# Two dense edge matrices of a graph network, built two chunk groups at a time

## The chip, the cores and the metric

The kernel runs on one core of one Trainium2 chip. The metric is the device time of one execution in microseconds. Before the change the median of three runs is 4106.67 us (4102.92 to 4108.06).

## The reference, cut to what matters

Four graph layers over N = 3125 nodes and E = 100000 edges sorted by their target, D = 128 features; after each layer comes x + layer(x), normalized over the features.

```python
# layer 0: weighted sum over edges, then one product
support = x @ weight
out0 = segment_sum(edge_weight[:, None] * support[src], dst) + bias
# layer 1: a product for each of 8 relations, gathered by (src, type), added by dst
H = einsum('nd,rhd->nrh', x, W)
out1 = zeros.at[dst].add(H[src, edge_type] + b[edge_type])
# layer 2: mean over neighbours, twice
h_neigh = segment_sum(h[src], dst) / max(deg, 1)
h = h @ W_self + h_neigh @ W_neigh + b
# layer 3: attention over neighbours, 4 heads
```

The sums of layers 0 and 2 go by dense matrices that the kernel builds once: for layer 0 the sum of the edge weights of each (source, target) pair, for layer 2 the number of edges of each pair. Layer 1 and layer 3 gather rows by edge.

## The kernel before, in words

Nodes lie in NB = 25 blocks of 128. Edges lie in chunks of 128; QD = 8 targets make a group of columns, and a window is WK = 2 chunks that fall into one such group. There are WN = 792 windows, and each yields a tile of 128 x CW (CW = 200) of a dense matrix: for each of its two chunks TensorE multiplies a one-hot matrix of 128 x 128 by one of 128 x 200 and adds the two products in PSUM. VectorE's flush then writes the tile to a staging slot, adding the last slot times a keep factor (1 where the window goes on with the group of the one before, else 0), and SP stores the slot at the window's place in DRAM. The places are read from `place_row` into registers at the start of each turn of SP's loop (L421).

The weight loop (layer 0, f32) has 66 turns of WSTEP = 12 windows. For window w: VectorE makes the first one-hot with the weights, `hot_key[.., 0]` (L855), and the first cell one-hot, `key_cell[.., 0]` (L856), both for the window after next, and flushes window w (`flush_weights`, L862). POOL makes the second weighted one-hot (L556). ScalarE makes the second cell one-hot in two steps, Abs of the distance (L641) and Relu of one minus it (L644). TensorE multiplies (`weigh_window`, L1374, four instructions a window) into one of four banks. The one-hots have HOTS = 3 slots, the staging WSLOTS = 4. Before each Abs, ScalarE waits for its own last Relu (`cell_hot`), before each Relu for its own Abs (`cell_off`) and for a free slot (`weights_summed`). After it the matrix is read back and multiplied with the nodes, and the rest of layer 0 follows.

The count loop (bf16, entries 0 and 1) has 44 turns of 18 windows and runs inside the aggregation of layer 1. The aggregation takes edges in steps of 128 and halves of 8 steps: POOL gathers the 8 row blocks of a half from `rel_tab` (L566), two halves in turn, VectorE prepares the one-hots of a half (`prepare_half`, four instructions, L845), TensorE loads eight block numbers into registers and multiplies one step after the other into the block's place in PSUM (L1278, two instructions a step). POOL gathers the next half into a buffer once `half_done` tells that it was multiplied. A turn has two such halves, and after each step TensorE takes a window (`between`, `count_window`, L1300, two instructions), after the last step two. The other seven PSUM banks hold the sums of layer 1, so all windows use the one bank `aux`: `count_window` waits until the window before is flushed (`counts_flushed`), and the flush (`flush_counts`, L899) waits for the products (`counts_added`) and for its staging slot to be stored (`counts_stored`, CSLOTS = 3). For a window VectorE makes `hot_lo[.., 0]` (L890) and two `hot_node` (L892), ScalarE `hot_lo[.., 1]` in two steps, Abs (L665) and Relu (L668). VectorE prepares a half before windows 3 and 12 of a turn. SP stores each staging slot (L455).

Both loops are written out by hand for each engine, and semaphores alone tie the engines together.

## Time and profile before

| | |
|---|---|
| median of 3 runs | 4106.67 us |
| profiled execution | 4109.05 us |
| its span, first to last instruction | 4107.2 us |
| mean granted TensorE clock | 0.733 of full speed |
| busy: TensorE, VectorE, ScalarE, POOL | 2878.1, 2974.2, 1574.6, 2328.1 us |

No engine is busy for more than 72% of the span. The kernel is a row of stages with different limits, so the shares of the whole say little; a stage is read by its stretch, and within a stretch by the order in which the engines wait for one another.

### The profile page before, as it was taken

Reading aid. Unit: us, or ns where it says so; the run is one execution under the profiler, and the core shown is the slowest. Engines: PE = TensorE matmul, PEld = TensorE weight load, DVE = VectorE, ACT = ScalarE, POOL = GpSimd, SP = SyncE. Lnnn points to the kernel's source line nnn. Section 1 sums busy time; section 2 is a strip of 40 time slices with the busy share of each in tenths; the row PEclk is TensorE's granted clock in tenths of the full one; section 3 lists DMA queues with packets and bytes.
Section 4 is the critical chain, followed back from the end, with each engine's and each line's share of the span. In section 5 each row is a group of like instructions: output and inputs, shape, how many; then the busy total and the mean of one; then the engine's idle time right before and its main releaser. Section 6 shows DMA issues by size and latency. Waiting matters only on the chain.

```text
span 4107.2 us, 76850 instructions
## 1 busy us (share of the span) xinstructions
PE 2878.1 (70%) x13590; PEld 2162.0 (53%) x13591; DVE 2974.2 (72%) x8766; ACT 1574.6 (38%) x3618; POOL 2328.1 (57%) x2461
## 2 busy tenths in 40 slices
PE   0888888888965666666666653979578760678775
PEld 0555555554434444444444443868467750577774
DVE  6788888886054777777777755940599971799988
ACT  0788888884012555555555531010100000222221
POOL 2677777774017666665666661000277777777774
PEclk9999999999985555555555556979676755677776
DMA  5222222225632333333333332737277763466663
GB/s 113 78 94 94 93 95 94 94 94 214 245 132 69 112 113 113 112 112 112 113 112 112 112 96 109 279 130 277 61 239 239 239 215 124 144 196 192 193 192 111
DMA packets 363616, 582.09 MB, mean 142 GB/s; under 512 B 63089, under 2 KB 285967, under 8 KB 357233
## 3 DMA queue, kind: packets, MB, share of 16 engines
q1 hardware_dynamic: 297736, 443.21, 31.8%
q0 software_dynamic: 53680, 109.61, 10.5%
q10 hardware_dynamic: 12144, 28.65, 1.9%
q8 instruction: 21, 0.34, 0.0%
q14 instruction: 35, 0.28, 0.0%
HBM read 368.84 MB, written 212.39 MB: 142 GB/s over the span
## 4 chain that ended last, share of the span: by engine, by line
POOL 22%; PE 19%; ACT 19%; DVE 18%; issue 17%; DVEq 2%; DMA 2%; ACTq 1%; SPq 1%; POOLq 0%
POOL arena L572 18%; ACT arena L644 9%; ACT arena L641 9%; PE aux L1300 7%; DVE arena L899 6%; DVE T L1040 3%; PE acc L1389 3%; PE acc L1364 3%; POOL arena L566 3%; PE acc L1278 2%; PE acc L1351 1%; DVE arena L892 1%; DMA count_tab<-arena 1%; DVEq L899 1%; ACTq L641 1%
## 5 line engine op out<-in xcount | busy, mean ns | idle before, releaser
L572 POOL DMA_INDIRECT arena<-key_tab,idx_src x808 | 820.8, 1016 | 718.3 <-DMA key_tab<-Y 459.3
L566 POOL DMA_INDIRECT arena<-rel_tab,idx_rel x806 | 788.9, 979 | 722.3 <-PE acc L1278 260.3
L1374 PE MATMUL acc<-arena 128*128 128x200 f32 x3168 | 751.8, 359 | 115.4 <-ACT arena L644 3.4
L556 POOL TENSOR_SCALAR arena<-T,arena 128x128 f32<-128x128 f32 x792 | 673.0, 850 | 222.6 <-PE acc L1374 189.7
L1374 PEld LDWEIGHTS acc<-arena 128*128 128x128 f32 x3168 | 509.3, 190 | 358.0 <-ACT arena L644 357.9
L1278 PE MATMUL acc<-arena 128*128 128x128 f32 x1612 | 536.1, 448 | 157.9 <-DMA arena<-rel_tab,idx_rel 78.6
L1300 PE MATMUL aux<-arena 128*128 128x200 bf16 x1584 | 393.4, 351 | 320.1 <-DVE arena L899 318.4
L1278 PEld LDWEIGHTS acc<-arena 128*128 128x128 f32 x1612 | 425.8, 331 | 205.2 <-issue 195.6
L899 DVE SCALAR_TENSOR_TENSOR arena<-arena,src_block,aux 128x200 f32<-128x200 f32 x792 | 333.5, 421 | 257.9 <-PE aux L1300 229.1
L668 ACT ACTIVATE arena<-arena,ones 128x128 bf16<-128x128 bf16 x792 | 317.8, 401 | 393.8 <-PE aux L1300 368.2
L862 DVE SCALAR_TENSOR_TENSOR arena<-arena,src_block,acc 128x200 f32<-128x200 f32 x792 | 334.5, 422 | 108.0 <-PE acc L1374 79.0
L641 ACT ACTIVATE arena<-T,arena 128x200 f32<-128x200 f32 x792 | 365.7, 462 | 106.7
L1300 PEld LDWEIGHTS aux<-arena 128*128 128x128 bf16 x1584 | 122.9, 109 | 520.3 <-ACT arena L668 366.4
L644 ACT ACTIVATE arena<-arena,ones 128x200 f32<-128x200 f32 x792 | 365.8, 462 | 25.7
L1431 PE MATMUL acc<-s_src,arena 128*128 128x100 f32 x1612 | 306.4, 368 | 95.6 <-DVE arena L1090 90.8
L892 DVE TENSOR_SCALAR arena<-cell_no,arena 128x200 bf16<-128x200 f16 x1588 | 359.9, 272 | 0.0
L665 ACT ACTIVATE arena<-cell_no,arena 128x128 bf16<-128x128 f16 x792 | 317.9, 401 | 106.7
L1431 PEld LDWEIGHTS acc<-s_src,arena 128*128 128x128 f32 x1612 | 284.4, 274 | 117.4 <-DVE arena L1090 117.4
L1476 PE MATMUL acc<-arena 128*128 128x128 f32 x1616 | 312.0, 371 | 31.3 <-DVE arena L1192 28.9
L1476 PEld LDWEIGHTS acc<-arena 128*128 128x128 f32 x1616 | 288.2, 276 | 40.4 <-issue 37.3
L855 DVE TENSOR_SCALAR arena<-T,arena 128x128 f32<-128x128 f32 x794 | 271.3, 342 | 13.8 <-issue 13.8
L856 DVE TENSOR_SCALAR arena<-T,arena 128x200 f32<-128x200 f32 x794 | 270.4, 341 | 0.0
(287 smaller groups left out, 3331.3 us busy)
## 6 DMA issues: line engine op xcount, KB each, us to landing
weight_tab<-arena SPq DMA_DIRECT2D x792, 100.0 KB, 1.7
count_tab<-arena SPq DMA_DIRECT2D x792, 100.0 KB
arena<-count_tab SPq DMA_DIRECT2D x24, 3200.0 KB, 10.4
arena<-rel_rows SPq DMA_DIRECT2D x101, 512.0 KB
arena<-lo_rows SPq DMA_DIRECT2D x100, 512.0 KB, 4.5
arena<-weight_tab SPq DMA_DIRECT2D x24, 1600.0 KB, 7.6
stash<-arena ACTq DMA_DIRECT2D x50, 512.0 KB
T<-stash SPq DMA_DIRECT2D x50, 512.0 KB, 3.7
```

The source lines that it names most:

```text
L556: nc.gpsimd.tensor_scalar(hot_key[:, w % HOTS, 1, :], cell_no[:, 0:P], key_col[:, 1, w:w + 1], weight_col[:, 1, w:w + 1], ALU.is_equal, AL ...
L566: nc.gpsimd.indirect_dma_start(rows[:, it % 2, k, :], None, rel_tab.rearrange("n (r f) -> (n r) f", r=R), bass.IndirectOffsetOnAxis(ap=idx ...
L572: nc.gpsimd.indirect_dma_start(rows[:, p, k, :], None, key_tab, bass.IndirectOffsetOnAxis(ap=idx_src[:, t:t + 1], axis=0)).then_inc(gather ...
L641: nc.scalar.activation(off_cell[:, i % 2, :], cell_no[:], ACT.Abs, bias=cell_col[:, 1, ds(j * WSTEP + i, 1)]).then_inc(cell_off, 1)
L644: nc.scalar.activation(key_cell[:, i % HOTS, 1, :], off_cell[:, i % 2, :], ACT.Relu, bias=ones[:, 0:1], scale=-1.0).then_inc(cell_hot, 1)
L892: last = V.tensor_scalar(hot_node[:, u, k, :], cell_no16[:], node_col[:, k, ds(w, 1)], None, ALU.is_equal)
L899: V.scalar_tensor_tensor(count_stage[:, u, :], count_stage[:, (u - 1) % CSLOTS, :], keep_row[:, ds(w, 1)], aux[:, 0:CW], ALU.mult, ALU.add ...
L1278: last = M.matmul(acc[:, ds(blk[k] * D, D)], onehot[:, p, k, :], rows[:, p, k, :], start=False, stop=True, skip_group_check=True)
L1300: last = M.matmul(aux[:, 0:CW], hot_lo[:, i % HOTS, k, :], hot_node[:, i % HOTS, k, :], start=k == 0, stop=k == WK - 1)
L1374: last = M.matmul(acc[:, i % WSLOTS * 512:i % WSLOTS * 512 + CW], hot_key[:, i % HOTS, k, :], key_cell[:, i % HOTS, k, :], start=k == 0, s ...
L1431: last = M.matmul(acc[:, col:col + NB * H], onehot_t[:, p, k * P:(k + 1) * P], s_src[:].rearrange("p b h -> p (b h)"), start=True, stop=True)
L1476: M.matmul(acc[:, ds(blk[k] * D, D)], onehot[:, p, k, :], msg[:, p, k, :], start=False, stop=True, skip_group_check=True)
```

## The change

Both loops handle windows in pairs. In the weight loop ScalarE makes two Abs (of the next pair, into three slots of two) and one Relu over 400 elements, whose waits are for its own work of a pair earlier; the one-hots have HOTS = 4 slots; VectorE takes over the second weighted one-hot of every fourth window from POOL. In the count loop the two windows of a pair lie in the two halves of the bank `aux`: TensorE issues four products and raises one semaphore, VectorE flushes twice; the one-hots have PAIRS = 3 slots of two windows, the staging CSLOTS = 6 slots in three pairs; ScalarE makes three of the four `hot_lo` of a pair (three Abs and one Relu over 384 elements), VectorE one and four `hot_node`. VectorE prepares a half before pairs 2 and 6, TensorE takes a pair after every second step and one more at the end of a turn. The sign of the cell and place columns for ScalarE moves from the columns to the instruction's scale, which takes two small instructions away from VectorE, and two semaphores are merged into others. The diff, cut to its core:

```diff
-HOTS = 3
+HOTS = 4
+PAIRS = 3
-CSLOTS = 3
+CSLOTS = 6
...
             for w in range(WN):
-                pool.wait_ge(weights_summed, w + 1)
-                nc.gpsimd.tensor_scalar(hot_key[:, w % HOTS, 1, :], ...).then_inc(second_key_hot, 1)
+                if w % 4 < 3:
+                    pool.wait_ge(weights_summed, w + 1)
+                    nc.gpsimd.tensor_scalar(hot_key[:, w % HOTS, 1, :], ...).then_inc(second_key_hot, 1)
...
+            def cells_apart(w, s_):
+                for v in range(2):
+                    last = nc.scalar.activation(off_cell[:, s_, v, :], cell_no[:], ACT.Abs, bias=cell_col[:, 1, ds(w + v, 1)], scale=-1.0)
+                last.then_inc(cell_off, 1)
+            cells_apart(0, 0)
             with act.Fori(0, WN // WSTEP) as j:
-                for i in range(WSTEP):
-                    act.wait_ge(cell_hot, j * WSTEP + (i + 1))
-                    nc.scalar.activation(off_cell[:, i % 2, :], cell_no[:], ACT.Abs, bias=cell_col[:, 1, ds(j * WSTEP + i, 1)]).then_inc(cell_off, 1)
-                    act.wait_ge(cell_off, j * WSTEP + (i + 1))
-                    act.wait_ge(weights_summed, j * WSTEP + (i + 1))
-                    nc.scalar.activation(key_cell[:, i % HOTS, 1, :], off_cell[:, i % 2, :], ACT.Relu, ...).then_inc(cell_hot, 1)
+                for i in range(0, WSTEP, 2):
+                    act.wait_ge(cell_hot, j * (WSTEP // 2) + (i // 2 + 1))
+                    cells_apart(j * WSTEP + (i + 2), (i // 2 + 1) % PAIRS)
+                    act.wait_ge(cell_off, j * (WSTEP // 2) + (i // 2 + 1))
+                    act.wait_ge(weights_summed, j * WSTEP + (i + 2))
+                    nc.scalar.activation(key_cell[:, i % HOTS:i % HOTS + 2, 1, :], off_cell[:, i // 2 % PAIRS], ACT.Relu, ...).then_inc(cell_hot, 1)
...
+            def places_apart(w, s_):
+                for v in range(1, 2 * WK):
+                    last = nc.scalar.activation(off_lo[:, s_, v - 1, :], cell_no16[:, 0:P], ACT.Abs, bias=lo_col[:, v % WK, ds(w + v // WK, 1)], scale=-1.0)
+                last.then_inc(lo_off, 1)
...
+                    places_apart(j * (2 * WPH) + (2 * i + 2), (i + 1) % PAIRS)
+                    act.wait_ge(lo_off, j * WPH + (i + 1))
+                    act.wait_ge(counts_added, j * WPH + (i + 1))
+                    nc.scalar.activation(hot_lo[:, i % PAIRS, 1:2 * WK, :], off_lo[:, i % PAIRS], ACT.Relu, ...).then_inc(lo_hot, 1)
...
             def make_weights(w, u):
-                V.tensor_scalar(hot_key[:, u, 0, :], ...)
+                for k in range(2 if u == 3 else 1):
+                    V.tensor_scalar(hot_key[:, u, k, :], ...)
...
-            def flush_counts(w, u, stores, i):
-                dve.wait_ge(counts_stored[u], stores)
-                dve.wait_ge(counts_added, w + (HOTS + 1))
-                dve.wait_ge(counts_flushed, w + 2)
-                V.scalar_tensor_tensor(count_stage[:, u, :], ..., aux[:, 0:CW], ALU.mult, ALU.add).then_inc(counts_flushed, 1)
+            def flush_counts(w, pair, u, stores):
+                dve.wait_ge(counts_added, pair + (PAIRS + 1))
+                dve.wait_ge(counts_stored[u // 2], stores)
+                for v in range(2):
+                    dve.wait_ge(counts_flushed, w + (v + 2))
+                    V.scalar_tensor_tensor(count_stage[:, u + v, :], ..., aux[:, v * 256:v * 256 + CW], ALU.mult, ALU.add).then_inc(counts_flushed, 1)
...
+                def count_pair(pair, i):
+                    pe.wait_ge(nodes_hot, pair + 1)
+                    pe.wait_ge(lo_hot, pair + 3)
+                    pe.wait_ge(counts_flushed, pair * 2 + 2)
+                    for v in range(2 * WK):
+                        last = M.matmul(aux[:, v // WK * 256:v // WK * 256 + CW], hot_lo[:, i % PAIRS, v, :], hot_node[:, i % PAIRS, v, :],
+                                        start=v % WK == 0, stop=v % WK == WK - 1)
+                    last.then_inc(counts_added, 1)
...
                         def between(k):
-                            for i in range(h * WPH + k, h * WPH + (WPH if k == HALF - 1 else k + 1)):
-                                count_window(j * (2 * WPH) + i, i)
+                            if k % 2:
+                                count_pair(j * WPH + (h * (HALF // 2) + k // 2), h * (HALF // 2) + k // 2)
+                            if h and k == HALF - 1:
+                                count_pair(j * WPH + (WPH - 1), WPH - 1)
```

## Rows read from the trace of the kernel before

**Rows 1.** Stretches: start:end, length, busy PE, PEld, DVE, ACT, POOL, granted clock, DMA, GB/s.
```profile
117.00:982.00 865.00, 751.85 (x3168) 509.27 (x3168) 743.17 (x2380) 731.22 (x1584) 672.39 (x792) 1.00 0.28 94
...
1293.00:2434.00 1141.00, 741.20 (x3013) 497.93 (x3014) 878.79 (x3538) 635.75 (x1584) 688.87 (x712) 0.50 0.38 112
```

**Rows 2.** Groups by line and shape, ScalarE: count, busy us, mean ns of one, idle before.
```profile
L641 ACT ACTIVATE arena<-T,arena 128x200 f32<-128x200 f32 x792 | 365.7, 462 | 106.7
...
L668 ACT ACTIVATE arena<-arena,ones 128x128 bf16<-128x128 bf16 x792 | 317.8, 401 | 393.8 <-PE aux L1300 368.2 <-ACT arena L665 23.6 <-PEq L1313 1.9
```

**Rows 3.** Time line of the weight loop: start us, length us, engine, line, idle before.
```profile
500.90 0.34 DVE L855 TENSOR_SCALAR arena<-T,arena 128x128 f32<-128x128 f32 x1
501.15 0.46 ACT L644 ACTIVATE arena<-arena,ones 128x200 f32<-128x200 f32 x1
501.15 0.34 DVE L856 TENSOR_SCALAR arena<-T,arena 128x200 f32<-128x200 f32 x1
...
501.65 0.42 DVE L862 SCALAR_TENSOR_TENSOR arena<-arena,src_block,acc 128x200 f32<-128x200 f32 x1 [0.15 <-PE acc L1374]
...
501.75 0.46 ACT L641 ACTIVATE arena<-T,arena 128x200 f32<-128x200 f32 x1
...
502.24 0.46 ACT L644 ACTIVATE arena<-arena,ones 128x200 f32<-128x200 f32 x1
```

**Rows 4.** The flush of the count loop: count, duration ns, first and last start us.
```profile
L899 DVE SCALAR_TENSOR_TENSOR arena<-arena,src_block,aux x792: 406/422/425, 1302.8 to 2432.4; 128x200 f32<-128x200 f32 x198
```

**Rows 5.** Time line of the count loop, TensorE and VectorE, plain windows.
```profile
1810.67 0.49 PE L1300 MATMUL aux<-arena 128*128 128x200 bf16 x2 [0.24 <-DVE arena L899]
...
1810.96 0.68 PE L1278 MATMUL acc<-arena 128*128 128x128 f32 x2
...
1811.31 0.42 DVE L899 SCALAR_TENSOR_TENSOR arena<-arena,src_block,aux 128x200 f32<-128x200 f32 x1 [0.26 <-PE aux L1300]
1811.64 0.25 DVE L890 TENSOR_SCALAR arena<-cell_no,arena 128x128 bf16<-128x128 f16 x1
...
1811.81 0.45 DVE L892 TENSOR_SCALAR arena<-cell_no,arena 128x200 bf16<-128x200 f16 x2
...
1811.87 0.49 PE L1300 MATMUL aux<-arena 128*128 128x200 bf16 x2 [0.24 <-DVE arena L899]
```

**Rows 6.** Time line of VectorE: a half prepared between two flushes, and a late store.
```profile
1806.68 0.42 DVE L899 SCALAR_TENSOR_TENSOR arena<-arena,src_block,aux 128x200 f32<-128x200 f32 x1 [0.25 <-PE aux L1300]
...
1807.03 1.42 DVE L845 TENSOR_TENSOR arena<-iota_row,rel_col 128x256 f32<-128x256 f32 x4
...
1808.91 0.41 DVE L899 SCALAR_TENSOR_TENSOR arena<-arena,src_block,aux 128x200 f32<-128x200 f32 x1
...
1848.02 0.42 DVE L899 SCALAR_TENSOR_TENSOR arena<-arena,src_block,aux 128x200 f32<-128x200 f32 x1 [0.62 <-DMA count_tab<-arena]
```

**Rows 7.** SP's load of places: duration ns min/median/max, first and last start us.
```profile
L421 SPq TENSOR_LOAD <-place_row x110: 775/832/3808, 83.4 to 2407.7; - x110
```

**Rows 8.** ScalarE's five copies: by line (durations in ns), and on the time line.
```profile
L654 ACT COPY T<-acc x5: 692/710/735, 1129.4 to 1131.7; 128x640 f32<-128x640 f32 x5
...
1129.40 3.08 ACT L654 COPY T<-acc 128x640 f32<-128x640 f32 x5 [148.94 <-PE acc L1389]
```

**Rows 9.** VectorE where its weight loop turns: first instruction of a turn.
```profile
511.01 0.35 DVE L855 TENSOR_SCALAR arena<-T,arena 128x128 f32<-128x128 f32 x1 [0.21 <-issue]
```

**Rows 10.** DMA issues by line: count, KB each, median us from issue to landing.
```profile
weight_tab<-arena SPq DMA_DIRECT2D x792, 100.0 KB, 1.7
```

**Rows 11.** Time line of TensorE: one product alone, two without a wait.
```profile
1799.65 0.37 PE L1300 MATMUL aux<-arena 128*128 128x200 bf16 x1
...
1816.47 0.54 PE L1300 MATMUL aux<-arena 128*128 128x200 bf16 x2
```

**Rows 12.** Time line of POOL: first and sixth of the eight gathers of a half.
```profile
1800.77 0.98 POOL L566 DMA_INDIRECT arena<-rel_tab,idx_rel  x1 [3.84 <-PE acc L1278]
...
1807.06 1.20 POOL L566 DMA_INDIRECT arena<-rel_tab,idx_rel  x1 [0.30 <-issue]
```

More of the change, by code:

```diff
@@ L337, in gnn_kernel @@
             "nodes_hot lo_off lo_hot counts_added counts_flushed group_counted group_reduced degrees_known")
-        counts_stored = [sem(f"counts_stored{u}") for u in range(CSLOTS)]
+        counts_stored = [sem(f"counts_stored{u}") for u in range(PAIRS)]
         counts_loaded = [sem(f"counts_loaded{u}") for u in range(ABUFS)]
@@ L448, in _ @@
                     sp.dma_start(rel_tab[ds((i * GB + k) * P, P), :], h_slot[k]).then_inc(products_stored[k], 16)
-            for u in range(CSLOTS):
-                sp.nop().then_inc(counts_stored[u], 16)
+            for u in range(PAIRS):
+                sp.nop().then_inc(counts_stored[u], 32)
             with sp.Fori(0, WLOOPS) as j:
@@ L454, in _ @@
                     sp.wait_ge(counts_flushed, j * (2 * WPH) + (i + 3))
-                    sp.dma_start(count_tab[:, ds(place[i] * CW, CW)], count_stage[:, i % CSLOTS, :]).then_inc(counts_stored[i % CSLOTS], 16)
+                    sp.dma_start(count_tab[:, ds(place[i] * CW, CW)], count_stage[:, i % CSLOTS, :]).then_inc(counts_stored[i // 2 % PAIRS], 16)
             sp.wait_ge(half_done[1], 2 + HALVES)
-            for u in range(CSLOTS):
-                sp.wait_ge(counts_stored[u], 16 * (1 + WN // CSLOTS))
+            for u in range(PAIRS):
+                sp.wait_ge(counts_stored[u], 32 * (1 + WN // CSLOTS))
             for a in (2, 3):
@@ L780, in _ @@
             V.tensor_copy(W1T[:], acc[:, 0:R * D]).then_inc(w1_turned, 1)
-            dve.wait_ge(keep_turned, 1)
+            dve.wait_ge(window_fields_turned, 1)
             then(V.tensor_copy(keep_row[:], acc[:, 2 * 512:2 * 512 + WALL]))
@@ L887, in read_columns, with make_counts @@
                     V.tensor_copy(turned_cols[:, r * 512:(r + 1) * 512], aux[:]).then_inc(node_fields_read, 1)
[L889 to L892 removed]
+            def make_counts(w, s_):
+                V.tensor_scalar(hot_lo[:, s_, 0, :], cell_no16[:, 0:P], lo_col[:, 0, ds(w, 1)], None, ALU.is_equal)
+                for v in range(2 * WK):
+                    last = V.tensor_scalar(hot_node[:, s_, v, :], cell_no16[:], node_col[:, v % WK, ds(w + v // WK, 1)], None, ALU.is_equal)
                 last.then_inc(nodes_hot, 1)
[L895 to L900 removed]
+            def flush_counts(w, pair, u, stores):
[3 more added lines that the diff above has]
+                    dve.wait_ge(counts_flushed, w + (v + 2))
+                    V.scalar_tensor_tensor(count_stage[:, u + v, :], count_stage[:, (u + v - 1) % CSLOTS, :], keep_row[:, ds(w + v, 1)],
+                                           aux[:, v * 256:v * 256 + CW], ALU.mult, ALU.add).then_inc(counts_flushed, 1)
             def over(v, g=slice(0, NB)):
@@ L1293, in turn_nodes @@
                         last.then_inc(node_fields_turned, 1)
-                def count_window(w, i):
-                    pe.wait_ge(nodes_hot, w + 1)
-                    pe.wait_ge(lo_hot, w + 2)
-                    pe.wait_ge(counts_flushed, w + 2)
-                    for k in range(WK):
-                        last = M.matmul(aux[:, 0:CW], hot_lo[:, i % HOTS, k, :], hot_node[:, i % HOTS, k, :],
-                                        start=k == 0, stop=k == WK - 1)
+                def count_pair(pair, i):
+                    pe.wait_ge(nodes_hot, pair + 1)
+                    pe.wait_ge(lo_hot, pair + 3)
+                    pe.wait_ge(counts_flushed, pair * 2 + 2)
+                    for v in range(2 * WK):
+                        last = M.matmul(aux[:, v // WK * 256:v // WK * 256 + CW], hot_lo[:, i % PAIRS, v, :], hot_node[:, i % PAIRS, v, :],
+                                        start=v % WK == 0, stop=v % WK == WK - 1)
                     last.then_inc(counts_added, 1)
@@ L1311, in aggregate @@
                 half(5, 2, 1, HALF)
-                for _ in range(HOTS):
+                for _ in range(PAIRS):
                     pe.nop().then_inc(counts_added, 1)
@@ L1366, in count_products, with weigh_window @@
                     last.then_inc(group_counted, 1)
-            def weigh_window(w, i):
+            def weigh_window(w, i, pair, second):
                 pe.wait_ge(keys_hot, w + 1)
-                pe.wait_ge(cell_hot, w + 2)
-                pe.wait_ge(second_key_hot, w + 1)
+                pe.wait_ge(cell_hot, pair + 3)
+                if i % 4 < 3:
+                    pe.wait_ge(second_key_hot, second)
                 pe.wait_ge(weights_flushed, w + 1)
```

82 lines of the change are left out of this document (36 added, 46 removed).

## The prediction

> **What bounds the kernel now.** I read the stretches first, to see which of the kernel's stages the edit touches and how long they are: the loop that builds the first dense matrix (the weight loop of layer 0) fills 117 to 982 us, and the loop that builds the second (the count loop of layer 1, with the aggregation of layer 1 running through it) fills 1293 to 2434 us [rows 1]. Nothing else in the diff lies in a loop, so the other 2,100 us should stay. Then I read each loop on its time line, since a busy share says little about a loop whose engines hand work round.
>
> Weight loop, 792 windows. ScalarE runs Abs and then Relu of each window, 0.46 us each [rows 2]. The next Abs starts 0.14 us after the Relu has ended, the Relu 0.03 us after the Abs; from Abs to Abs it is 1.09 us, and 792 times 1.09 is the whole 865 us [rows 1, 3]. Both gaps are waits on ScalarE's own last instruction: the Abs waits for `cell_hot`, which the Relu before it raised, the Relu for `cell_off`. So ScalarE's own chain sets the period. VectorE is next: it starts hot_key (L855), 0.25 us later the cell one-hot (L856), then the flush (L862), which begins with 0.15 us of idle time that TensorE ended [rows 3]. Behind a flush the next instruction starts after 0.33 to 0.34 us [rows 5]. TensorE is fed at the full clock here (granted 1.00, the 2.4 GHz level). POOL's second one-hot takes 672 us of 865, or 0.85 us a window [rows 1].
>
> Count loop, 44 turns of 18 windows. From the first flush (L899) to the last it is 1129.6 us for 791 steps, so 25.7 us a turn [rows 4]. In the plain part a window takes 1.20 us, and it is a ring of two engines through the one bank `aux`: products of the window start at 1810.67, end at 1811.16, flush at 1811.31 to 1811.73, next products at 1811.87 [rows 5]. ScalarE is three windows ahead and waits for TensorE; VectorE makes its one-hots beside the products and idles 0.25 us. Eighteen times 1.20 is 21.7; the other 4.1 us of a turn are the two prepared halves on VectorE (flush to flush 2.23 instead of 1.20 [rows 6]), the two half starts of TensorE with their register loads and the loop's turn, and a late store in every other turn (0.62 us of idle time, [rows 6]). The late store comes from SP, whose load of 18 places takes up to 3.8 us [rows 7].
>
> **The change in the weight loop.** ScalarE now runs two Abs and one Relu over 400 elements for two windows, and each of its waits is for something finished a pair earlier. A Relu of 400: 128 elements took 401 ns and 200 took 462 [rows 2], 0.85 ns an element, so 462 + 170 = 0.63 us. A pair is 0.46 + 0.46 + 0.63 = 1.55 us and the gaps. No row shows ScalarE's Abs back to back without a wait; the ends are the 0.14 us gap three times (1.97 us a pair, 0.98 a window) and the overlap that five copies show, which took 3.08 us where one takes about 0.71 (0.59 from start to start, [rows 8]), which gives some 1.2 us a pair, 0.6 a window. I take the value near the copies, since they too have nothing to wait for. Then ScalarE needs 0.6 to 0.75 us a window and is out of the way.
>
> Late next is VectorE. Start to start it needs 0.25 to 0.26 for L855, as much for L856 if nothing holds the flush, and 0.34 for the flush: 0.85 us a window. The edit gives it POOL's second hot_key in every fourth window, the same instruction as L855, 0.26/4 = 0.065. At each turn of its loop (12 windows) the next hot_key comes after 0.21 us of idle time, where it otherwise starts 0.08 before the flush has ended [rows 5, 9]; today this hides in the 0.15 us idle spells, then it is bare: 0.29/12 = 0.025. Sum 0.94 us a window.
>
> Does anything else reach 0.94? TensorE has four products a window, busy 752 us of 865 [rows 1], so 0.95 us a window with the fill of each window's first product, which a product that need not wait does not show. With one-hot slots for four windows it can run up to two windows ahead of the flush; its latency is covered. POOL has three windows of four at 0.85 and about 0.1 of wait: 0.71. ScalarE's Relu of a pair waits for the pair before last, whose products end some 1.9 us before TensorE wants the new pair. The store of a window lands 1.7 us after its issue [rows 10] and the slot is wanted 3.8 us later. So 792 × 0.94 = 745 us for 864: 119 us less.
>
> Here a page speaks against the sum. The rows show that VectorE starts its next instruction before the last one ends (0.25 us against a duration of 0.34 [rows 3]). The Trainium skill, "VectorE: DVE Perf Modes", section "The DRAIN you can't avoid", says that the next operation does not start until the pipe has emptied; by it the durations would have to be added. By that rule, this case's trace does not agree; what it would do here is rival (d).
>
> **The change in the count loop.** For a pair TensorE issues four products into the two halves of the bank, VectorE flushes twice. Products: two take 0.49 us, and two more add 200 columns each; where two follow one another without a wait they take 0.54 and one 0.37, so 0.17 each [rows 5, 11]: 0.83 us. Then 0.15 to the flush, 0.42, a wait of the second flush on the first, 0.42, and 0.14 to the next products. The second flush's wait is not in the trace; its ends are the 0.03 us and the 0.14 us of ScalarE's waits on itself [rows 3]. I take 0.14: that gap too is the one with register work behind it. A pair: 0.83 + 0.15 + 0.42 + 0.14 + 0.42 + 0.14 = 2.10 us, against 2.41 for two windows (1.99 at the low end). Between the products lie now four aggregation products instead of two; two take 0.68 us today and hide [rows 5], four need some 1.2 us of the 1.27 that are free, and still hide. VectorE makes five one-hots beside TensorE's part: 0.34 after the second flush starts, 0.17, four times 0.18 [rows 5] is 1.23 us, TensorE's part from the same point 1.54, so 0.31 us are idle. The one hot_lo a pair that moves to ScalarE saves VectorE time that was hidden: nothing. ScalarE has three Abs and a Relu of 384 elements, 1.8 us busy in 2.10 even unoverlapped, and three pairs of slots.
>
> A prepared half costs 4 × 0.335 = 1.34 us on VectorE [rows 6] less the idle 0.31: 1.03 as now, twice. The half starts and the loop's turn cost about 1.75 us of the 4.1 today (4.1 − 2.05 − 0.3); the register loads stay, so I keep 1.65. The late store goes: the store of a turn's first pair lands at worst some 7.6 us after the last flush of the turn before (3.8 us of load [rows 7], about 1.8 us of SP's steps and issues, 2 us to land), and with three pairs of slots its slot is wanted after three pairs, a half start and a prepared half, at about 9.5. A turn: 9 × 2.10 + 2.05 + 1.65 = 22.6 us for 25.7, 44 times: 137 us less. (With the low end of the unknown wait: 181 less.)
>
> What may be late next is POOL's gather. It issues five steps in 6.3 us and so eight in 10.0, with an idle time of up to 3.8 us before each half that TensorE's end of a half ended [rows 12]; a turn cannot be shorter than some 20.4 us. 22.6 keeps clear. After the loop, the last seven halves run at the gather's pace and keep their time.
>
> **Sum.** The profiled execution took 4109.1 us with a span of 4107.2, 0.06% over the median of 4106.7, so the differences carry over: 4106.7 − 119 − 137 = 3850.7; I say 3850.
>
> **Rivals.**
> (a) TensorE's clock. The count loop runs at a granted clock of 0.50 throughout, the 1.2 GHz level [rows 1], while the weight loop runs at 2.4 GHz. Pairs put more products in less time. If the clock rose, the four products would take about 0.6 instead of 0.83, VectorE's one-hots (1.79 us a pair with the flushes) and the gather (20.4 a turn) would become the bound: 20.4 × 44 = 898 us, 234 less in place of 137, so 3755. Against it: nothing in 1141 us raised the clock before. The Trainium skill, "TensorE: Matmul & The Clock Gate", section "What's actually happening", says that the default is throttled and activity releases it, which is the direction of this rival. Chance 0.14.
> (b) ScalarE not freed. If each of its instructions costs the 0.14 us gap, the weight loop runs at 0.98 to 1.0 us: 792 × 0.055 = 44 us of the gain gone, 3895. For it: every wait-free gap I have is of another instruction. Chance 0.11.
> (c) The gather takes over the count loop. VectorE's wide instructions stretch an issue from 0.95 to 1.20 us in the traced half [rows 12]; if all were so, a half would need 12 us and a turn 24.2: 1065 us, 67 less in place of 137, so 3920. It decides from about 1.4 us an issue. Chance 0.08.
> (d) Slower: VectorE's instructions don't overlap in the new order, from one cause, the pipe that has to empty. Weight loop: 0.34 + 0.34 + 0.42 + 0.085 + 0.025 = 1.21 us, 958 us, 94 more; count loop: 0.42 + 0.14 + 0.42 + 0.25 + 4 × 0.27 = 2.31 a pair and 25.7 a turn, no gain. 4200. It decides from an overlap of less than about 0.04 us an instruction (1.10 + 0.085 + 0.025 against 1.09, over three). Against it: the 0.25 for 0.34, the pattern of all 792 windows [rows 3]. Chance 0.04.
> (e) That nothing changes, because the pairing is undone by a wait I have not seen: 0.01.
>
> **Chances and range.** Forecast 0.62 (own range 3805 to 3885: the low end of the second flush's wait on one side, 0.03 us a window and 0.3 us a turn on the other). The range 3750 to 3920 takes in (a) and (b) and stops at (c). Within 0.2% (8 us) is about what a measurement of this kernel can tell from no change. Faster 0.95, same 0.01, slower 0.04.
>
> **What would show it.** Right: weight loop near 745 us, VectorE with next to no idle time before L862 and ScalarE waiting for TensorE; second one-hots on POOL 594 times. Count loop near 994 us, flush starts alternating about 0.56 and 1.54 us, granted clock still 0.50, no idle time that a count_tab store ended. Wrong: ScalarE without idle time in the weight loop (b); a clock above 0.50 in the count loop (a); POOL's idle time before a half gone (c); L855 to L856 at 0.34 us (d). Least certain is the wait between the two flushes, 0.11 us × 396 = 44 us.

## The result, and the profile after

The changed kernel takes 3797.4 us (median of 4 runs, 3791.1 to 3801.7), the kernel before 4106.1 beside it: a ratio of 0.925 (0.923 to 0.926). The prediction was 3850, with a range of 3750 to 3920. Both loops got shorter by more than was forecast. The profiled execution has a span of 3795.0 us, 312 less than before.

The two loops, in stretches with the columns of [rows 1]:

```profile
117.00:844.00 727.00, 688.19 (x3168) 508.71 (x3168) 723.57 (x2575) 532.50 (x1188) 601.63 (x593) 1.00 0.34 112
1156.00:2125.00 969.00, 623.05 (x3009) 485.04 (x3009) 812.36 (x3128) 587.99 (x1579) 682.61 (x715) 0.60 0.44 132
```

The exact lengths come from the flushes of each loop: count, duration in ns (minimum/median/maximum), first and last start.

```profile
L877 DVE SCALAR_TENSOR_TENSOR arena<-arena,src_block,acc x792: 401/409/424, 120.0 to 843.2; 128x200 f32<-128x200 f32 x198
...
L914 DVE SCALAR_TENSOR_TENSOR arena<-arena,src_block,aux x792: 401/422/425, 1165.5 to 2123.3; 128x200 f32<-128x200 f32 x198
```

The weight loop went from 862.0 us (flush to flush, 119.6 to 981.6 before) to 723.2, 139 less where 119 were predicted. The count loop went from 1129.6 [rows 4] to 957.8, 172 less where 137 were predicted. Their sum, 311, is the result; what stands ahead of the loops, between them and behind them moved by 0.5, 1.1 and 3.1 us.

Five groups of the page, those that answer to [rows 2 to 5]: busy us, mean ns of one, idle time before and its releaser.

```profile
L558 POOL TENSOR_SCALAR arena<-T,arena 128x128 f32<-128x128 f32 x594 | 602.8, 1024 | 153.5 <-PE acc L1392 121.1
...
L914 DVE SCALAR_TENSOR_TENSOR arena<-arena,src_block,aux 128x200 f32<-128x200 f32 x792 | 333.1, 421 | 152.4 <-PE aux L1315 92.9
...
L877 DVE SCALAR_TENSOR_TENSOR arena<-arena,src_block,acc 128x200 f32<-128x200 f32 x792 | 324.9, 410 | 3.4 <-PE acc L1392 2.9
...
L652 ACT ACTIVATE arena<-arena,ones 128x400 f32<-128x400 f32 x396 | 249.7, 630 | 189.9 <-PE acc L1392 189.9
...
L871 DVE TENSOR_SCALAR arena<-T,arena 128x200 f32<-128x200 f32 x794 | 252.9, 319 | 0.0
```

ScalarE's Relu of 400 elements takes the 0.63 us of the sum and now waits 190 us for TensorE; the weight loop's flush waits for nothing (3.4 us in 792). No idle time of L914 stands against a store of `count_tab` any more. POOL has 594 second one-hots; each is longer than before, 1024 ns for 850 (672.39 us over 792 [rows 1]).

Three windows of VectorE in the weight loop, on its time line:

```profile
500.37 0.33 DVE L870 TENSOR_SCALAR arena<-T,arena 128x128 f32<-128x128 f32 x1
500.63 0.31 DVE L871 TENSOR_SCALAR arena<-T,arena 128x200 f32<-128x200 f32 x1
500.86 0.41 DVE L877 SCALAR_TENSOR_TENSOR arena<-arena,src_block,acc 128x200 f32<-128x200 f32 x1
501.19 0.59 DVE L870 TENSOR_SCALAR arena<-T,arena 128x128 f32<-128x128 f32 x2
501.70 0.31 DVE L871 TENSOR_SCALAR arena<-T,arena 128x200 f32<-128x200 f32 x1
501.94 0.41 DVE L877 SCALAR_TENSOR_TENSOR arena<-arena,src_block,acc 128x200 f32<-128x200 f32 x1
```

Start to start: 0.26 from L870 to L871, 0.23 to the flush, 0.33 to the next window, 0.82 in all; with the second one-hot of every fourth window (x2 at 501.19) it is 1.08. The Trainium skill, "VectorE: DVE Perf Modes", section "The DRAIN you can't avoid", has the next operation wait until the pipe is empty, and adds that one which isn't held starts earlier; the prediction took the first half of this as the rule. The trace shows the second half: instructions of 0.33 and 0.31 us start 0.26 and 0.23 us apart, and in the kernel before one of 0.34 us was followed after 0.25 [rows 3].

ScalarE in the same stretch, a Relu of two windows and the two Abs of the next pair:

```profile
499.42 0.63 ACT L652 ACTIVATE arena<-arena,ones 128x400 f32<-128x400 f32 x1 [0.42 <-PE acc L1392]
500.01 0.81 ACT L642 ACTIVATE arena<-T,arena 128x200 f32<-128x200 f32 x2
501.31 0.63 ACT L652 ACTIVATE arena<-arena,ones 128x400 f32<-128x400 f32 x1 [0.48 <-PE acc L1392]
```

Two Abs of 0.45 us take 0.81 together, so they start 0.36 apart. ScalarE needs 0.59 + 0.81 us a pair and waits the rest of 1.89: freed, as forecast. The Trainium skill, "ScalarE: Activation LUTs", section "What ACT_TABLE_LOAD costs", says that an ACTIVATE with a pointer as bias takes about 280 ns and 0.833 ns an element, and that two back to back overlap by about 93 ns. The trace agrees: 0.63 us at 400 elements against its 0.61, 0.45 less 0.36 against its 0.09.

TensorE in the count loop, part of one turn and the start of the next:

```profile
1504.74 0.85 PE L1315 MATMUL aux<-arena 128*128 128x200 bf16 x4 [0.37 <-DVE arena L914]
1505.38 1.11 PE L1293 MATMUL acc<-arena 128*128 128x128 f32 x4
1506.86 0.85 PE L1315 MATMUL aux<-arena 128*128 128x200 bf16 x4 [0.37 <-DVE arena L914]
1507.50 0.94 PE L1293 MATMUL acc<-arena 128*128 128x128 f32 x4
1510.00 0.52 PE L1315 MATMUL aux<-arena 128*128 128x200 bf16 x4 [1.56 <-DVE arena L914]
1511.79 0.85 PE L1315 MATMUL aux<-arena 128*128 128x200 bf16 x4 [1.27 <-DVE arena L914]
1513.30 1.22 PE L1293 MATMUL acc<-arena 128*128 128x128 f32 x4 [0.66 <-issue]
1514.31 0.87 PE L1315 MATMUL aux<-arena 128*128 128x200 bf16 x4
```

VectorE at the same turn, and a pair whose two flushes stand apart:

```profile
1505.82 0.99 DVE L914 SCALAR_TENSOR_TENSOR arena<-arena,src_block,aux 128x200 f32<-128x200 f32 x2 [0.24 <-PE aux L1315]
1506.72 1.44 DVE L859 TENSOR_TENSOR arena<-iota_row,rel_col 128x256 f32<-128x256 f32 x4
...
1512.87 0.98 DVE L914 SCALAR_TENSOR_TENSOR arena<-arena,src_block,aux 128x200 f32<-128x200 f32 x2
...
1515.51 0.42 DVE L914 SCALAR_TENSOR_TENSOR arena<-arena,src_block,aux 128x200 f32<-128x200 f32 x1 [0.58 <-PE aux L1315]
1516.09 0.42 DVE L914 SCALAR_TENSOR_TENSOR arena<-arena,src_block,aux 128x200 f32<-128x200 f32 x1 [0.15 <-DVE arena L914]
```

A plain pair takes 2.12 us (1504.74 to 1506.86; 2.10 was predicted), the same from flush to flush. The second flush waits 0.15 us for the first: of the two ends of that unknown, 0.03 and 0.14, the high one was right. Flush starts alternate 0.56 and 1.56 us. What is new is at the ends of a half. TensorE's last pair of a turn starts at 1511.79. Behind the loop's branch, at 1512.32, TensorE's sequencer (the part that takes the instructions) loads the registers for 0.59 us, beside the products and the two flushes; the aggregation goes on at 1513.30. In the middle of a turn, where no branch stands ahead of it, the load begins 0.1 us behind the pair's first product.

```profile
L1287 PEldq TENSOR_LOAD <-block_row x1: 591/591/591, 1512.3 to 1512.3; - x1
```

Flush to flush this turn costs 2.64 us, 0.52 over a plain pair. Before, the same place cost 2.35 where a plain window cost 1.20:

```profile
1506.35 0.42 DVE L899 SCALAR_TENSOR_TENSOR arena<-arena,src_block,aux 128x200 f32<-128x200 f32 x1 [0.25 <-PE aux L1300]
1508.70 0.42 DVE L899 SCALAR_TENSOR_TENSOR arena<-arena,src_block,aux 128x200 f32<-128x200 f32 x1 [1.18 <-PE aux L1300]
```

Over all turns (means of the flush intervals) the two half starts cost 0.50 + 1.14 + 0.09 = 1.73 us a turn before (within the turn, at the turn, and one window behind it) and 0.13 + 0.61 = 0.74 now. And the granted clock of the loop is 0.60, not 0.50: the four products take 0.85 us at most places, but 0.52 at 1510.00, behind a prepared half. So it is in a fifth to two fifths of the turns for the two pairs about each prepared half, and for hardly any other pair. Two short stretches give the clock at either place (0.50 is the 1.2 GHz level, 1.00 that of 2.4 GHz):

```profile
1504.70:1507.50 2.80, 2.39 (x13) 2.01 (x13) 2.41 (x10) 1.85 (x6) 2.19 (x3) 0.50 0.48 141
1509.00:1511.00 2.00, 0.52 (x4) 0.29 (x4) 1.86 (x10) 0.68 (x3) 1.42 (x2) 1.00 0.27 84
```

### The profile page after: what moved, and what is told of

It is laid out like the page before. It is cut to its first block, busy times and chain, and to the rows that moved or that the text cites. A ratio compares the mean times of both kernels' runs of the same rounds, so it can differ in the third digit from the quotient of the medians.

```text
span 3795.0 us, 74785 instructions
## 1 busy us (share of the span) xinstructions
PE 2687.2 (71%) x13590; PEld 2142.4 (56%) x13591; DVE 2891.8 (76%) x8565; ACT 1331.6 (35%) x3227; POOL 2252.4 (59%) x2263
## 4 chain that ended last, share of the span: by engine, by line
DVE 29%; POOL 24%; issue 21%; PE 19%; DVEq 5%; DMA 1%; ACT 1%; SPq 1%; ACTq 0%; POOLq 0%
POOL arena L574 20%; DVE arena L914 5%; PE aux L1315 5%; DVE arena L877 4%; DVE T L1055 4%; PE acc L1407 4%; PE acc L1381 4%; POOL arena L568 3%; DVE arena L870 3%; DVE arena L906 3%; PE acc L1293 3%; DVE arena L871 2%; PE acc L1368 1%; DVE arena L859 1%; DVEq L914 1%
## 5 line engine op out<-in xcount | busy, mean ns | idle before, releaser
L1392 PE MATMUL acc<-arena 128*128 128x200 f32 x3168 | 688.2, 353 | 40.8 <-DVE arena L877 31.7
L558 POOL TENSOR_SCALAR arena<-T,arena 128x128 f32<-128x128 f32 x594 | 602.8, 1024 | 153.5 <-PE acc L1392 121.1
L1392 PEld LDWEIGHTS acc<-arena 128*128 128x128 f32 x3168 | 508.7, 189 | 220.4 <-POOL arena L558 105.7
L1315 PE MATMUL aux<-arena 128*128 128x200 bf16 x1584 | 318.4, 352 | 284.3 <-DVE arena L914 284.1
L1293 PE MATMUL acc<-arena 128*128 128x128 f32 x1612 | 417.5, 414 | 140.7 <-DMA arena<-rel_tab,idx_rel 84.4
L1293 PEld LDWEIGHTS acc<-arena 128*128 128x128 f32 x1612 | 359.0, 312 | 180.2 <-issue 176.6
L914 DVE SCALAR_TENSOR_TENSOR arena<-arena,src_block,aux 128x200 f32<-128x200 f32 x792 | 333.1, 421 | 152.4 <-PE aux L1315 92.9
L1315 PEld LDWEIGHTS aux<-arena 128*128 128x128 bf16 x1584 | 173.9, 129 | 386.3 <-DVE arena L914 370.2
L673 ACT ACTIVATE arena<-cell_no,arena 128x128 bf16<-128x128 f16 x1191 | 384.7, 386 | 0.0
L683 ACT ACTIVATE arena<-arena,ones 128x384 bf16<-128x384 bf16 x396 | 243.2, 614 | 372.5 <-PE aux L1315 371.8
L1494 PE MATMUL acc<-arena 128*128 128x128 f32 x1616 | 311.8, 371 | 36.4 <-DVE arena L1207 34.6
L870 DVE TENSOR_SCALAR arena<-T,arena 128x128 f32<-128x128 f32 x992 | 330.5, 351 | 0.1
L652 ACT ACTIVATE arena<-arena,ones 128x400 f32<-128x400 f32 x396 | 249.7, 630 | 189.9 <-PE acc L1392 189.9
L1494 PEld LDWEIGHTS acc<-arena 128*128 128x128 f32 x1616 | 288.5, 277 | 45.6 <-issue 43.3
L871 DVE TENSOR_SCALAR arena<-T,arena 128x200 f32<-128x200 f32 x794 | 252.9, 319 | 0.0
```

Source lines behind the costliest of these rows:

```text
L558: nc.gpsimd.tensor_scalar(hot_key[:, w % HOTS, 1, :], cell_no[:, 0:P], key_col[:, 1, w:w + 1], weight_col[:, 1, w:w + 1], ALU.is_equal, AL ...
L870: V.tensor_scalar(hot_key[:, u, k, :], cell_no[:, 0:P], key_col[:, k, ds(w, 1)], weight_col[:, k, ds(w, 1)], ALU.is_equal, ALU.mult)
L914: V.scalar_tensor_tensor(count_stage[:, u + v, :], count_stage[:, (u + v - 1) % CSLOTS, :], keep_row[:, ds(w + v, 1)], aux[:, v * 256:v * ...
L1293: last = M.matmul(acc[:, ds(blk[k] * D, D)], onehot[:, p, k, :], rows[:, p, k, :], start=False, stop=True, skip_group_check=True)
L1315: last = M.matmul(aux[:, v // WK * 256:v // WK * 256 + CW], hot_lo[:, i % PAIRS, v, :], hot_node[:, i % PAIRS, v, :], start=v % WK == 0, s ...
L1392: last = M.matmul(acc[:, i % WSLOTS * 512:i % WSLOTS * 512 + CW], hot_key[:, i % HOTS, k, :], key_cell[:, i % HOTS, k, :], start=k == 0, s ...
```

## The experiments

**1 and 2. Each loop alone.** First the weight loop as changed and the count loop put back to what it was, then the reverse.

```diff
-CSLOTS = 6
+CSLOTS = 3
...
-            def flush_counts(w, pair, u, stores):
+            def flush_counts(w, u, stores, i):
...
```

```diff
-HOTS = 4
+HOTS = 3
...
-                for i in range(0, WSTEP, 2):
+                for i in range(WSTEP):
```

> The weight loop as changed, the count loop as before. Theory (each loop gains on its own, from its own ring): first to last flush of the weight loop 723 us as in the changed kernel, count loop 1130 us as before, total about 3968 us (4106 less 138), ratio 0.966. Rival (the loops share something, such as the granted clock that the weight loop leaves behind): the count loop moves too, and the total differs from 3968 by more than 8 us.

> The count loop as changed, the weight loop as before. Theory: weight loop 862 us from first to last flush, count loop 958 us, total about 3935 us (4106 less 172), ratio 0.958. Granted clock of the count loop 0.60 as in the changed kernel. If the higher clock there came from the shorter weight loop, it would be 0.50 here and the loop some us longer.

The first took 3969.8 us, 0.966 (0.964 to 0.968) of the kernel before. Its weight loop lasts 723.4 us from first to last flush, its count loop 1131.4, at the old clock. The second took 3927.3, 0.956 (0.954 to 0.957), with loops of 862.4 and 956.9 us. The count loops, in stretches, one kernel each:

```profile
1156.00:2298.00 1142.00, 741.59 (x3013) 496.87 (x3013) 876.91 (x3535) 635.44 (x1583) 683.57 (x712) 0.50 0.38 112
```

```profile
1292.00:2260.00 968.00, 626.34 (x3017) 487.92 (x3018) 813.53 (x3136) 590.13 (x1583) 682.33 (x714) 0.59 0.46 132
```

Each loop's gain is its own, to 1 us, and the higher clock (0.59 against 0.50) comes from the pairs in the count loop, not from what runs ahead of it. The totals add up less well: 139.7 and 182.2 are 322 us, both together gave 309. The 9 us that the second kernel gained beyond its count loop lie behind the loops, in stages that the edit doesn't touch: from the last flush to the end its profiled execution takes 1662 us, where it was 1675 before and 1672 in the changed kernel. Why is open.

**3. POOL makes every second one-hot again.** The changed kernel, without VectorE's one in four.

```diff
-                if w % 4 < 3:
-                    pool.wait_ge(weights_summed, w + 1)
-                    nc.gpsimd.tensor_scalar(hot_key[:, w % HOTS, 1, :], ...)
+                pool.wait_ge(weights_summed, w + 1)
+                nc.gpsimd.tensor_scalar(hot_key[:, w % HOTS, 1, :], ...)
...
-                for k in range(2 if u == 3 else 1):
+                for k in range(1):
```

> The changed kernel with POOL making the second weighted one-hot of every window, as before, and VectorE none of them. Theory that VectorE sets the pace of the changed weight loop: VectorE's need falls by 0.26/4 = 0.065 us a window, but POOL's instruction takes 1.02 us there and waits about 0.1 for its slot, so POOL becomes the bound at 1.05 to 1.12 us a window: weight loop 830 to 890 us, total 3900 to 3960, slower than the changed kernel (3797). Rival: POOL's 1.02 us is only its waiting for VectorE, it keeps up, and the loop runs at VectorE's 0.85: 675 us, total 3750.

It took 3762.8 us, 0.915 (0.912 to 0.917): faster than the changed kernel, against my theory and close to its rival (3750). I had read 1024 ns as what POOL needs; its groups here say otherwise.

```profile
L557 POOL TENSOR_SCALAR arena<-T,arena 128x128 f32<-128x128 f32 x792 | 695.2, 891 | 34.3 <-DVE arena L819 32.6
...
L869 DVE TENSOR_SCALAR arena<-T,arena 128x128 f32<-128x128 f32 x794 | 305.6, 385 | 0.0
```

All 792 fit in 695 us at 891 ns each, without idle time inside the loop, and the weight loop lasts 695.1 us. VectorE, relieved of 198 instructions, is no longer what sets the pace alone: its first one-hot got longer (385 ns for 351). So that part of the change cost 28 us (723 less 695) and brought nothing; the pairs without it shorten the loop by 167 us.

**4. The prepared half spread out.** The four instructions of `prepare_half` (L859) stand one by one ahead of the one-hots of four pairs, rather than together in one pair.

```diff
-                    for h in range(2):
-                        if i == (2, 6)[h]:
-                            prepare_half(1, j * 2 + (2 * WFIRST + 1 + h), (1 + h) % 2, HALF)
+                    if i < HALF:
+                        h = i // (HALF // 2)
+                        prepare_part(j * 2 + (2 * WFIRST + 1 + h), (1 + h) % 2, i % (HALF // 2), i % (HALF // 2) == 0)
```

> The changed kernel with the four instructions that prepare a half spread over four pairs of the count loop, one ahead of each pair's one-hots, in place of four together before pairs 2 and 6. Theory: VectorE idles 0.24 to 0.33 us in each plain pair beside TensorE's products, and one instruction takes 0.335 from start to start, so nearly all of 2 x 1.04 us a turn is hidden; then POOL's gather sets the pace at 20.3 to 20.6 us a turn in place of 21.8: count loop 900 to 915 us, total 3740 to 3755. Rival: the ring and VectorE are already balanced, each spread instruction lengthens its pair by 0.1 us or more, and the turn stays above 21 us: total over 3770.

It took 3741.0 us, 0.911 (0.909 to 0.912), and its count loop 901.8 us, 20.5 a turn for 21.8. VectorE's idle 0.3 us of each pair takes in one instruction of 0.335, so of the 2.09 us that two prepared halves cost nearly all go, but a later bound gives 0.8 of them back. Its page names it:

```profile
L568 POOL DMA_INDIRECT arena<-rel_tab,idx_rel x806 | 785.7, 975 | 502.4 <-issue 254.9
...
L1301 PE MATMUL acc<-arena 128*128 128x128 f32 x1612 | 409.2, 408 | 173.3 <-DMA arena<-rel_tab,idx_rel 144.5
```

TensorE's idle time before an aggregation step ended with a gather that landed for 144.5 us, for 84.4 in the changed kernel. And POOL's idle time before a gather that TensorE's end of a half ended, 78.7 us in the changed kernel, is down to 3.1: POOL issues without a pause. This is the floor of 20.4 us a turn that the prediction read from POOL's issues [rows 12]; the engine of rival (c), though at the pace of the traced issues and not at the stretched 1.4 us that the rival needs. It stands about 1.3 us a turn below the changed kernel.

**5. Abs ahead, without pairs.** From the kernel before: only the Abs of the next window moves ahead of the Relu of this one, so that neither waits for what ScalarE has just issued.

```diff
-        off_cell = hot_work[:, 2800:2800 + 2 * CW].rearrange("p (s c) -> p s c", s=2)
+        off_cell = hot_work[:, 2800:2800 + 3 * CW].rearrange("p (s c) -> p s c", s=3)
...
-                    nc.scalar.activation(off_cell[:, i % 2, :], cell_no[:], ACT.Abs, ...).then_inc(cell_off, 1)
+                    cell_apart(j * WSTEP + (i + 1), (i + 1) % 3)
...
-                pe.wait_ge(cell_hot, w + 2)
+                pe.wait_ge(cell_hot, w + 3)
```

> The kernel before, with one edit in the weight loop: ScalarE makes the Abs of the next window ahead of the Relu of this one (three slots for it), so both of its waits on itself are for something a window old. Nothing is paired, POOL makes all second one-hots. Theory (ScalarE's waits on itself set the old period, not the fixed cost of its instructions): ScalarE needs about 0.75 us a window, then POOL's 0.88 and VectorE's 0.85 set the pace, weight loop 690 to 720 us, total 3935 to 3965. Rival (the merged Relu of 400 elements is what helps): two instructions a window still cost ScalarE 0.92 us and more, weight loop 740 to 860 us.

It took 3938.5 us, 0.959 (0.958 to 0.961): 172 us less than the kernel before, where experiment 1 gained 140. Experiment 1 also carries the one-hots moved to VectorE, which cost 28 us (experiment 3), so the Abs ahead gains about what the pairs do without them. ScalarE runs as many instructions, of the same length, as before:

```profile
499.74 0.46 ACT L649 ACTIVATE arena<-arena,ones 128x200 f32<-128x200 f32 x1
500.11 0.45 ACT L640 ACTIVATE arena<-T,arena 128x200 f32<-128x200 f32 x1
500.67 0.46 ACT L649 ACTIVATE arena<-arena,ones 128x200 f32<-128x200 f32 x1
```

Relu to Abs is 0.37 us now, where before it was 0.60 (501.15 to 501.75 [rows 3]). So the two waits of ScalarE on its own last instruction set the old period, as the prediction read it. Merging two Relus into one was not needed for this loop. In this profiled execution the loop lasts 678.7 us, 0.857 a window, 11 us under what I had expected, and POOL (869 ns each, 678.1 us busy) is as full as VectorE. It is the fastest of the five executions, 3923.9 us; the others took 11 to 22 us more.

**6 and 7. Register loads left out.** In the halves with windows between their steps TensorE takes the block numbers of an earlier half, so its 88 register loads are gone; once on the kernel before, once on the changed one.

```diff
+                fixed = []
+
...
-                    _, blk = nc.values_load_multi_w_load_instructions(
+                    _, blk = (None, fixed[0]) if between else nc.values_load_multi_w_load_instructions(
...
+                    fixed[:] = [blk]
```

> The kernel before without TensorE's register loads of the block numbers in the 88 halves of the count loop (the sums of layer 1 go to the wrong blocks). Theory for my over-sized half starts: in the old ring of 1.20 us the load of 0.6 to 0.9 us does not fit beside one window's flush, so it costs 0.5 us in the middle of a turn and some 0.7 at the turn: count loop 1130 less about 50, 1080 us. Rival (the half starts cost what they do for other reasons, branch or first step): under 15 us less.

> The changed kernel with the same register loads left out. Theory: the load starts 0.1 us after the pair's first product and lies beside the four products and two flushes of 2.12 us, so it is nearly hidden already: count loop 958 less 5 to 25 us. Rival: as much less as in the kernel before, about 50 us.

Each has one time. The kernel before went to 4068.1 us and its count loop to 1087.1: 43 less. Flush to flush, the half start within a turn fell from 1.71 to 1.20 and the turn itself from 2.35 to 1.33, together 1.52 us a turn or 67 us; 25 came back as a longer wait for the late store (idle time of L899 that a `count_tab` store ended, 11.7 us before and 33.6 here). The changed kernel went to 3765.0 and its count loop to 917.1, 41 less. At the two half starts it won 0.05 + 0.50 = 0.55 us a turn, 24 us in all; the other 17 are not at a half start: several pairs there take 1.88 us in place of 2.12, with their products at the higher clock (granted 0.65 for the loop, against 0.60). So the loads' own cost is 1.52 us a turn before and 0.55 after; the rest of it lies under the pair. By the totals alone the rival would look right (43 and 41 us, where my theory allowed 5 to 25 for the second); the half starts of the theory came out at 24, and the clock, which I had not thought of, brought the other 17.

**8. POOL quiet.** The changed kernel, with POOL's one-hots left out after the third window (TensorE reads what lies in the slots).

```diff
-                if w % 4 < 3:
+                if w < 3:
...
-                if i % 4 < 3:
-                    pe.wait_ge(second_key_hot, second)
+                if i < 3:
+                    pe.wait_ge(second_key_hot, i + 1)
```

> The changed kernel with POOL's one-hots of the weight loop left out after the third window (the weight matrix is wrong). Theory (VectorE alone sets the changed loop's pace): 723 us stays within 10 us. Rival (POOL and VectorE hold each other up, since POOL's instruction takes 1.02 us beside the busier VectorE and 0.85 before): VectorE's instructions get shorter and the loop falls to 690 us or less.

It took 3791.8 us (one time), with a weight loop of 713.0 us in place of 723.2. VectorE alone sets the pace, POOL's own work costs it 10 us.

**9 and 10. The parts put together.** First the Abs-ahead weight loop with the changed count loop, then that and the spread halves.

```diff
-                for i in range(0, WSTEP, 2):
-                    act.wait_ge(cell_hot, j * (WSTEP // 2) + (i // 2 + 1))
-                    cells_apart(j * WSTEP + (i + 2), (i // 2 + 1) % PAIRS)
+                for i in range(WSTEP):
+                    act.wait_ge(cell_hot, j * WSTEP + (i + 1))
+                    cell_apart(j * WSTEP + (i + 1), (i + 1) % 3)
```

> The count loop as changed (pairs), and in the weight loop only ScalarE's Abs one window ahead, no pairs, three slots, POOL with all second one-hots. Theory (the pairs help the count loop; in the weight loop only ScalarE's waits on itself mattered, and VectorE's extra one-hots cost more than they gave): weight loop 679 us as with the Abs ahead alone, count loop 958 us, total about 3753 us (3797 less 44). Rival (the two edits disturb each other): over 3775.

> The same with the preparing of the halves spread over the pairs. Theory: weight loop 679 us, count loop 902 us at the pace of POOL's gather, total about 3697 us, ratio 0.900. Rival (the gather takes back what one loop gives): over 3720.

The first took 3760.1 us, 0.915 (0.914 to 0.917), 7 over what I expected; the second 3709.1 (5 runs, 3705.5 to 3717.4), 0.904 (0.902 to 0.905), 12 over. It is the fastest of all, 88 us or 2.3% under the changed kernel: a weight loop of 684.5 us and a count loop of 905.1. The profiled execution of the first is the slowest of its four, 3772.1 us, and its weight loop takes 695.7 us where 679 were expected. VectorE's time line shows how. One window of experiment 8, in which POOL is quiet, then one of experiment 5 and one of experiment 9, whose weight loops are the same but for the sign in ScalarE's Abs:

```profile
502.57 0.34 DVE L870 TENSOR_SCALAR arena<-T,arena 128x128 f32<-128x128 f32 x1
502.83 0.32 DVE L871 TENSOR_SCALAR arena<-T,arena 128x200 f32<-128x200 f32 x1
503.06 0.41 DVE L877 SCALAR_TENSOR_TENSOR arena<-arena,src_block,acc 128x200 f32<-128x200 f32 x1
503.39 0.60 DVE L870 TENSOR_SCALAR arena<-T,arena 128x128 f32<-128x128 f32 x2
```

```profile
500.50 0.33 DVE L860 TENSOR_SCALAR arena<-T,arena 128x128 f32<-128x128 f32 x1
500.75 0.34 DVE L861 TENSOR_SCALAR arena<-T,arena 128x200 f32<-128x200 f32 x1
501.01 0.40 DVE L867 SCALAR_TENSOR_TENSOR arena<-arena,src_block,acc 128x200 f32<-128x200 f32 x1
501.34 0.33 DVE L860 TENSOR_SCALAR arena<-T,arena 128x128 f32<-128x128 f32 x1
```

```profile
500.63 0.39 DVE L867 TENSOR_SCALAR arena<-T,arena 128x128 f32<-128x128 f32 x1
500.94 0.31 DVE L868 TENSOR_SCALAR arena<-T,arena 128x200 f32<-128x200 f32 x1
501.18 0.41 DVE L874 SCALAR_TENSOR_TENSOR arena<-arena,src_block,acc 128x200 f32<-128x200 f32 x1
501.51 0.39 DVE L867 TENSOR_SCALAR arena<-T,arena 128x128 f32<-128x128 f32 x1
```

With POOL quiet the starts are 0.26, 0.23 and 0.33 us apart. In experiment 5 the second step is longer (0.25, 0.26, 0.33), in experiment 9 the first (0.31, 0.24, 0.33): 0.84 and 0.88 us for these windows, 0.82 with POOL quiet. POOL's one-hots run without a gap in both. Experiments 9 and 3 have the slower rhythm, 10.55 us a turn. Experiment 10 has both in one execution: its turns take 10.27 us up to 605 us and 10.55 from there on, which is why its loop lasts 684.5 us and not 679. The other three executions of experiment 9 took 9 to 17 us less than its profiled one, and four of experiment 5 took 11 to 22 us more; the rhythm may be the reason, but they left no trace. What sets the rhythm stays open; it is worth some 17 us of 700.

## Why the prediction was right, and where its steps were not

The forecast was 53 us (1.4%) too high, inside its own range of 3750 to 3920 but just under the narrower one of 3805 to 3885. Both loops gained more than their sums said, the weight loop by 20 us and the count loop by 35. The two misses have the same sign and different causes; that the time still lies in the wide range is owed to the room left for rival (a), which is not what filled it.

- **What bounds the weight loop.** Held. ScalarE's waits on itself were the period (experiment 5), ScalarE now waits for TensorE, and VectorE with almost no idle time is next. Rival (b) is out: a pair costs ScalarE 1.40 us of the 1.89 that pass in the rows above.
- **VectorE's sum, 0.94 us a window.** The term that was mis-sized is "as much for L856", 0.256 to the flush; it takes 0.23. The rest held: 0.26, 0.33, 0.065 for the fourth window's one-hot; turns and small waits took 0.3 us in twelve windows, as the 0.025 said. 10.95 us for twelve windows is 0.913; 0.03 us by 792 is the 22 us between 745 and 723. The 0.256 was not read: in the old trace TensorE held the flush at this place, and the step of L855 stood in for it. It is 0.23 with POOL quiet too (experiment 8) and 0.26 in experiment 5. The part of POOL that VectorE took over was counted rightly as a cost, but nothing asked whether it was needed; it was not (experiment 3).
- **The ring of a pair, 2.10 us.** Measured 2.12, and each piece of it: products 0.85 (0.83), 0.57 from flush to flush (0.56). The 0.14 us for the second flush's wait, called least certain, was right. A prepared half costs 1.04 and 1.05 (1.03).
- **Half starts and turn, "so I keep 1.65".** This is the other mis-sized term, and the largest: 0.74 us. The reading of today's cost, 1.75, was right (1.73). I took the register load for a fixed cost, since it stays. But it begins behind the first product of the last pair of a half, and what it has beside it grew from one flush and two products (1.20 us from ring to ring) to two flushes and four products (2.12), while the work added between the pair's end and the next pair, one more aggregation step (four products in 1.11 us for two in 0.68), is only some 0.43 us. So about 0.5 us of each load came under cover, 1.0 us a turn where I had allowed 0.1: 44 times 0.9 is 40 us. Leaving the loads out shows it from the other side, 1.52 us a turn before, 0.55 after (experiments 6 and 7).
- **The late store.** Gone, as worked out.
- **The clock, "still 0.50".** Missed. The loop ran at 0.60, rival (a) in part: at 2.4 GHz stand some of the pairs about a prepared half (0.52 us for four products). There VectorE, not the ring, mostly sets the next step. What is left over in the sum of a turn below is 0.1 us, some 4 us in all, and not the 97 of rival (a); I put it down to the clock. The Trainium skill, "TensorE: Matmul & The Clock Gate", section "What's actually happening", has activity release the throttle; the trace agrees in direction: with the count loop alone changed (experiment 2) TensorE does the same work in 957 us in place of 1130, with four count products and four aggregation products in a row for two and two, and the clock is 0.59. Which part of the pairing raises it, no run separates.
- **Rivals (c) and (d).** The gather is not the bound at 21.8 us a turn; it is at 20.5 (experiment 4). Instructions overlap in the new order as in the old.

The terms of the count loop add up: 9 × 2.12 + 2.09 + 0.74 = 21.91, less the 0.1 of the clock, is the measured 21.81.

## What to carry to other kernels

Ahead of merging instructions to relieve an engine, look whether its period is made of waits for its own last instruction: issuing the next item's first step ahead of this one's second gave as much here as pairs did, for one more slot (with the count loop paired in both, 3760.1 us in experiment 9 and 3762.8 in experiment 3). When a ring gets longer, cost again each fixed thing that starts inside it, since a longer ring covers more of it. And where work is moved from one engine to another to relieve it, ask first how long the other would take with all of it: POOL's one-hots took 1.02 us each with a quarter of them moved away and 0.89 with all of them, and the move cost 28 us.

## What was not expected of the hardware

- POOL's one-hot of 128 x 128 took 850 ns on average before, 1024 in the changed kernel, 891 and 869 where it made all of them: the same instruction, with VectorE's order beside it changed. In return one of VectorE's steps in a window is 0.03 to 0.06 us longer than with POOL quiet. The Trainium skill, "SBUF — State Buffer", section "Who interferes with whom", says that VectorE in its two-port modes and POOL contend for a shared pair of ports, which the first to issue holds for its whole instruction while the other is fully blocked. No row here shows the mode of an instruction. The traces show that the two slow each other, but VectorE is never held for a whole instruction of POOL (0.87 us): its longest steps in experiment 5 are 0.36 us for one that takes 0.23 with POOL quiet.
- One and the same loop has two rhythms, 0.857 and 0.88 us a window, and can change from one to the other within an execution (experiment 10, at 605 us).
- The granted clock of the count loop rose from 0.50 to 0.60 with the same products in it, and to 0.65 where the register loads were left out, though TensorE still waits for VectorE in most pairs (284 us of idle time before the products in the changed kernel).
- A wait of VectorE on its own last instruction starts it 0.15 us behind the end of that one (1516.09), while without a wait the next instruction starts 0.07 to 0.08 ahead of the end.
